# Token embedding ahead of a bidirectional Mamba block: bias products, base rows and zero products rearranged

## The diff under test

The bias products run for all tiles between the third and the fourth pixel block, and the last embedding product of a tile closes its sum. The base rows are laid out by the host as a full 128 x 5 x 192 array (480 KB) and loaded into the tile `xr`, which has no other use until the experts' stage; five pairs of TensorE passes and three PSUM banks go. VectorE scales the first batch before it takes the second batch's moments. Twelve zero products run ahead of the transposes, for twenty.

```diff
@@ -61,8 +61,8 @@
 R_LW, R_UB = 0, D
 RPAR = 2 * D
 
-T_TB, T_BASE = NP_, NP_ + D
-TROW = NP_ + 2 * D
+T_TB = NP_
+TROW = NP_ + D
 BATCHES = ((0, 1, 2), (3, 4))
 
 W_DOWN, W_XS, W_Z, W_UP, W_G = 0, 2 * BN, 2 * BN + CH, 2 * BN + 2 * CH, 2 * BN + 2 * CH + D
@@ -198,9 +198,6 @@
 
         MAIN, COPIED = (2, 4), 6
 
-        def base_at(t):
-            return ps[:, 5 + t // 2, (t % 2) * D:(t % 2 + 1) * D]
-
         MOST, LAST = 0, 1
 
         def parts_of(e):
@@ -237,7 +234,7 @@
         s_route = sem("routing_constants_loaded")
         s_tok = sem("token_rows_loaded")
         s_y = sem("embedding_in_psum")
-        s_base = sem("base_in_psum")
+        s_base = sem("base_loaded")
         s_ve = sem("variance_plus_eps")
         s_rs = sem("rstd_ready")
         s_zn = sem("normalised_tiles")
@@ -348,6 +345,7 @@
                 sp.dma_start(xT[:, k, :], a["xT"][:, k, :]).then_inc(s_px[k], 16)
                 if k == 2:
                     sp.dma_start(tokr[:], a["tokr"]).then_inc(s_tok, 16)
+            sp.dma_start(xr[:], a["base"]).then_inc(s_base, 16)
             sp.dma_start(ident[:], a["ident"]).then_inc(s_id, 16)
             sp.dma_start(xpw[:], a["xpw"]).then_inc(s_xpw, 16)
             sp.dma_start(sel0[:], a["sel0"]).then_inc(s_sel, 16)
@@ -770,11 +768,13 @@
                                                 ALU.subtract, ALU.mult))
 
             def token_scale(tiles):
-                dve.wait_ge(s_base, TILES)
+                dve.wait_ge(s_base, 16)
                 settle()
                 for t in tiles:
-                    step(V.scalar_tensor_tensor(h0[:, t, :], h0[:, t, :], rst[:, t, 0:1], base_at(t), ALU.mult, ALU.add))
+                    step(V.scalar_tensor_tensor(h0[:, t, :], h0[:, t, :], rst[:, t, 0:1], xr[:, t, :], ALU.mult, ALU.add))
                 settle()
+
+            def base_moments(tiles):
                 spread(tiles, 1, lambda t: h0[:, t, :])
                 add_eps(tiles, 1, s_ve)
 
@@ -787,12 +787,14 @@
             token_moments(early)
             dve.wait_ge(s_par, 16)
             token_centre(early)
-            token_moments(rest)
-            token_centre(rest)
             dve.wait_ge(s_rs, 1)
             token_scale(early)
+            token_moments(rest)
+            base_moments(early)
+            token_centre(rest)
             dve.wait_ge(s_rs, 2)
             token_scale(rest)
+            base_moments(rest)
             dve.wait_ge(s_rs, 3)
             normalise(early, 1, s_zn)
             dve.wait_ge(s_rs, 4)
@@ -1057,25 +1059,22 @@
             pe.wait_ge(s_idle, 1)
             keep_warm(8, 7)
 
-            def make_base(t):
-                mm(base_at(t), token_rows(t), tokr[0:2, T_BASE:T_BASE + D], start=True, stop=True).then_inc(s_base, 1)
-
             def embed(k, t):
-                mm(ps[:, t, 0:D], xT[:, k, t * P:(t + 1) * P], tokW[:, k, :], start=k == 0, stop=False)
+                return mm(ps[:, t, 0:D], xT[:, k, t * P:(t + 1) * P], tokW[:, k, :], start=k == 0, stop=k == PK - 1)
 
             for k in range(3):
                 pe.wait_ge(s_px[k], 32)
                 for t in range(TILES):
                     embed(k, t)
             pe.wait_ge(s_tok, 16)
-            for k in range(3, PK):
-                pe.wait_ge(s_px[k], 32)
+            for t in range(TILES):
+                mm(ps[:, t, 0:D], token_rows(t), tokr[0:2, T_TB:T_TB + D], start=False, stop=False)
             for t in range(TILES):
                 for k in range(3, PK):
-                    embed(k, t)
-                mm(ps[:, t, 0:D], token_rows(t), tokr[0:2, T_TB:T_TB + D], start=False, stop=True).then_inc(s_y, 1)
-            for t in range(TILES):
-                make_base(t)
+                    if t == 0:
+                        pe.wait_ge(s_px[k], 32)
+                    last = embed(k, t)
+                last.then_inc(s_y, 1)
             def transpose_tile(t, bank, ready, done):
                 pe.wait_ge(ready, t + 1)
                 for k in range(2):
@@ -1096,7 +1095,7 @@
                 last.then_inc(s_h, 1)
 
             pe.wait_ge(s_ve, 2)
-            keep_warm(20, 0)
+            keep_warm(12, 0)
             pe.wait_ge(s_id, 16)
             for t in range(3):
                 transpose_tile(t, t, s_zn, s_zt)
@@ -1468,9 +1467,10 @@
     tokr = np.zeros((2, TROW), f32)
     tokr[0, :NP_] = patch
     tokr[1, :NP_] = (np.arange(NP_) < N) & ~patch
-    tokr[0, T_TB:T_BASE] = I["L0_tok_b"]
-    tokr[0, T_BASE:] = I["L0_tok_ln_b"]
-    tokr[1, T_BASE:] = I["cls_tok"].reshape(D)
+    tokr[0, T_TB:] = I["L0_tok_b"]
+    base = np.zeros((NP_, D), f32)
+    base[tokr[0, :NP_] > 0] = I["L0_tok_ln_b"]
+    base[tokr[1, :NP_] > 0] = I["cls_tok"].reshape(D)
     chanp = np.concatenate([both("conv_w"), both("conv_b")[..., None], both("dt_b")[..., None], both("D")[..., None],
                             both("A_log")], axis=2)
     rowp = np.concatenate([I["L0_tok_ln_w"], I["L0_attn_up_b"]])[None]
@@ -1513,7 +1513,7 @@
     arrays = {
         "xT": xT.reshape(PK, P, NP_).transpose(1, 0, 2),
         "tokW": I["L0_tok_W"].T.reshape(PK, P, D).transpose(1, 0, 2),
-        "tokr": tokr,
+        "tokr": tokr, "base": base.reshape(TILES, P, D).transpose(1, 0, 2),
         "chanp": chanp, "rowp": rowp, "col96": col96, "w96": w96, "kcon": kcon,
         "xpw": xpw.reshape(CC, P, XROWS).transpose(1, 0, 2), "dtw": dtw,
         "outw": both("out_W"),
```

## The computation

```python
y = einsum("nsi,oi->nso", patchify(x), W) + b              # 16 images x 36 patches, 768 -> 192
h = (y - mean(y)) / sqrt(var(y) + 1e-5) * ln_w + ln_b      # token embedding
h = concatenate([broadcast(cls_tok), h], axis=1)           # 16 x 37 = 592 rows
z = (h - mean(h)) / sqrt(var(h) + 1e-5)
h = h + mamba_both_ways(z)         # down product, two selective scans, up product
h = h + moe(layernorm(h))          # top 2 of 8 experts, with capacity
```

## The kernel as it stood

| | before |
|---|---|
| median of 3 runs | 247.55 us (245.66 to 249.04) |
| the profiled execution's own time | 248.87 us |
| its span in the trace | 247.1 us |
| TensorE products busy | 218.6 us (88%) |
| VectorE busy | 151.3 us (61%) |
| GpSimd busy | 127.4 us (52%) |
| ScalarE busy | 116.8 us (47%) |
| mean granted clock of TensorE | 0.958 of full speed |

### Profiler output for the unedited kernel

How to read it: one execution, slowest core, us unless ns; L and a number is a source line. 1 busy time by engine, 2 the same in 40 slices (tenths; PEclk the granted TensorE clock), 3 DMA queues, 4 the chain that set the end, 5 groups by cost and what they waited for, 6 DMA issues and landing times.

```text
span 247.1 us, 3740 instructions
## 1 busy us (share of the span) xinstructions
PE 218.6 (88%) x1339; PEld 149.8 (61%) x1349; DVE 151.3 (61%) x261; ACT 116.8 (47%) x216; POOL 127.4 (52%) x111
## 2 busy tenths in 40 slices
PE   8899999899898889877898899979999999999950
PEld 4775745454554455533564466846568888888830
DVE  0048788967999899989989892475924121212010
ACT  0220367667778796876867752230533322222210
POOL 4013100047899997999998995220000154444552
PEclk9997999999999999999999999985899999999995
DMA  7999500100000000000000000020002468786422
GB/s 237 315 243 335 199 0 0 37 3 1 0 0 0 4 0 0 0 1 3 1 0 0 0 3 0 0 74 0 4 0 65 162 147 226 207 212 185 86 22 23
DMA packets 9116, 17.26 MB, mean 70 GB/s; under 512 B 1880, under 2 KB 5960, under 8 KB 9002
## 3 DMA queue, kind: packets, MB, share of 16 engines
q1 hardware_dynamic: 5770, 14.45, 18.2%
q0 software_dynamic: 1664, 1.08, 4.6%
q10 hardware_dynamic: 1664, 1.50, 2.3%
HBM read 14.99 MB, written 1.81 MB: 68 GB/s over the span
## 4 chain that ended last, share of the span: by engine, by line
PE 66%; DVE 12%; issue 8%; ACT 5%; DMA 4%; POOL 2%; SPq 1%; DVEq 0%; POOLq 0%; ACTq 0%
PE ps L1214 14%; PE ps L1381 8%; PE ps L1177 5%; PE ps L1388 5%; PE ps L1350 4%; PE ps L1395 4%; DMA xT<-xT_dram 3%; DVE xT L884 3%; PE ps L1045 3%; ACT Cs L605 2%; PE ps L1064 2%; DVE ps L875 2%; PE ps L1397 2%; PE ps L1323 2%; PE ps L1183 2%
## 5 line engine op out<-in xcount | busy, mean ns | idle before, releaser
L425 POOL TENSOR_TENSOR hc<-xT,Cs 128x592 f32<-128x592 f32 x24 | 34.5, 1439 | 27.6 <-ACT Cs L605 26.2
L884 DVE TENSOR_TENSOR_SCAN xT<-dA,ps 128x592 f32<-128x592 f32 x36 | 48.5, 1374 | 0.4
L605 ACT ACTIVATE Cs<-ps 128x592 f32<-128x592 f32 x47 | 31.1, 662 | 22.2 <-PE ps L1177 19.2
L425 POOL TENSOR_TENSOR xT<-xT,Cs 128x592 f32<-128x592 f32 x23 | 33.9, 1494 | 4.6 <-issue 3.4
L1214 PE MATMUL ps<-hc,ident 128*128 128x296 f32 x96 | 28.9, 427 | 1.1 <-POOL hc L425 1.0
L875 DVE TENSOR_TENSOR ps<-mix,ps 128x592 f32<-128x592 f32 x36 | 27.0, 769 | 4.4 <-PE ps L1177 3.2
L599 ACT ACTIVATE dA<-mix,negA 128x576 f32<-128x576 f32 x36 | 27.7, 772 | 0.8 <-DVE mix L861 0.8
L1010 DVE TENSOR_TENSOR act<-dA,ps 128x352 f32<-128x352 f32 x16 | 8.3, 521 | 32.2 <-ACT dA L687 31.8
L1214 PE MATMUL ps<-xT,ident 128*128 128x296 f32 x88 | 27.2, 431 | 0.0
L1177 PE MATMUL ps<-cparts,sel 96*128 96x512 bf16 x88 | 18.5, 291 | 6.4 <-ACT Cs L605 6.3
L411 POOL TENSOR_TENSOR rst<-veps,halfpow 128x3 f32<-128x3 f32 (+2 forms) x8 | 7.3, 912 | 28.9 <-DVE veps L755 22.5
(11 more groups left out here) (194 smaller groups left out, 368.3 us busy)
## 6 DMA issues: line engine op xcount, KB each, us to landing
w<-W_dram SPq DMA_DIRECT2D x8, 768.0 KB, 4.4
w<-W_dram SPq DMA_DIRECT2D x8, 384.0 KB, 3.5
xT<-xT_dram SPq DMA_DIRECT2D x6, 320.0 KB, 4.9
sel<-sel_dram SPq DMA_DIRECT2D x1, 1152.0 KB, 15.9
tokW<-tokW_dram ACTq DMA_DIRECT2D x6, 96.0 KB, 5.1
w<-w_dram ACTq DMA_DIRECT2D x1, 438.0 KB, 13.3
out_dram<-h SPq DMA_DIRECT2D x4, 96.0 KB
out_dram<-zrow SPq DMA_DIRECT2D x2, 132.0 KB
```

Source lines behind the costliest of these rows:

```text
L425: nc.gpsimd.tensor_tensor(hc[j], hs[j], Cs[j][:], ALU.mult).then_inc(s_hc[j], 1)
L605: nc.scalar.activation(Cs[j][:], across(COPIED), ACT.Copy).then_inc(s_Cs[j], 1)
L884: V.tensor_tensor_scan(hs[j], decayed, driven, 0.0, ALU.mult, ALU.add).then_inc(s_scan[j], 1)
```

## Forecast, written ahead of the run

Pixel transfers, TensorE and a VectorE and GpSimd chain bound the path to the first transposes in turn. Earlier, fewer zero products, less a later clock recovery, end about 2 to 3 us sooner, counted as 2.1: 245.4 us, range 243.3 to 247.4.

## Timing with the edit

New time over old: 0.9957, so close to no change.

| | before | changed |
|---|---|---|
| median of 20 executions | 246.64 us | 245.66 us |
| lowest to highest | 245.66 to 249.25 us | 245.22 to 246.23 us |
| ratio to before, 95% interval | | 0.9957 (0.9941 to 0.9973) |
| profiled execution: time, span | 248.87, 247.1 us | 245.22, 243.4 us |

The changed kernel is 1.0 us faster and its times spread much less. The two profiled executions are 3.7 us apart because each is an extreme of its kernel: that of before one of its longest, that of the changed kernel its shortest. A trace of one execution has to be placed in its kernel's spread before it is subtracted from another.

The account below looks back on a forecast made before the run.

Parts of the forecast that it names:

- The last tile 2.1 us earlier, the third 1.0 us, by bias products in the wait for pixels: Embedding on TensorE: bias products fill the 1.10 us pixel wait; about 0.5 us sticks out; base rows' 1.62 us also goes.
- Normalised tiles about 1.8 us earlier: VectorE in the front: first batch's scaling and moments no longer split by the second batch; tiles begin 1.8 us before 25.18.
- Zero products as what opens the transposes: TensorE before the first transposes: zero products run until 26.94 us; about 1 us earlier start, eight fewer save roughly 2.5 us.
- What is won in front passes through to the end: From the first transposes to the kernel's end: no end-of-kernel work changes, so the front's gain, counted 2.1 us, should remain.
- Half clock on the first transposes as the way to no gain: TensorE, idle longer, runs transposes and down products at half clock: their 3.79 us grow by up to 3 us, ending 248.4.

Follow-up runs that it names:

- second execution: The kernel before with no edit, profiled once more: median 246.92 us, ratio 1.0034 (0.9995 to 1.0073); the recorded execution took 245.21 us.

## Looking back

### Why the prediction was right, and which step of it failed

The time, 245.66 us, lies in the range and 0.3 us from the 245.4 us that was forecast, but that is in part luck. The forecast took 2.1 us off a median of three executions, 247.55 us. The median of twenty is 246.64 us and the gain 0.98 us, half of what was forecast: a start that was 0.9 us too high hid a gain that was 1.1 us too large. The front did move by about what was forecast, but only half of that reached the end.

Main cause of the gain: VectorE no longer waits for the products at the end of TensorE's queue. The kernel before (start us, us, engine, line, operation, tiles, count, idle before): the moments of the third tile and of the last, then the first scaling.

```profile
15.87 0.37 DVE L760 BATCH_NORM_STATS2 stats<-ps 128x6 f32<-128x192 f32 x1 [1.32 <-PE ps L1076]
...
19.25 0.36 DVE L760 BATCH_NORM_STATS2 stats<-ps 128x6 f32<-128x192 f32 x1 [1.22 <-PE ps L1076]
...
20.93 1.06 DVE L776 SCALAR_TENSOR_TENSOR h<-h,rst,ps 128x192 f32<-128x192 f32 x3 [0.20 <-POOL rst L411]
```

The changed kernel: the moments of the third tile, and those of the second batch, which no longer wait.

```profile
14.92 0.37 DVE L758 BATCH_NORM_STATS2 stats<-ps 128x6 f32<-128x192 f32 x1 [0.61 <-PE ps L1063]
...
18.06 0.63 DVE L758 BATCH_NORM_STATS2 stats<-ps 128x6 f32<-128x192 f32 x2
```

Behind the third tile VectorE of the kernel before waits 1.22 us for the last tile's bias product and 0.20 us for the base rows. From the third tile's moments to the normalised tiles it takes 9.31 us (15.87 to 25.18; 9.33 in a second execution), and 8.16 us in the changed kernel (14.92 to 23.08). That is 1.15 us of the 2.1 us by which the normalised tiles come earlier; the other 0.95 us (0.80 against the second execution) is the third tile itself, which the arrival of the pixels moves as well (its moments begin at 14.47 to 15.71 us in the traces with the bias products in front).

The transfer of the base rows is the part that could not be taken out alone. With the base rows formed by TensorE again and the rest as changed, VectorE waited 1.94 us for them, the same stretch took 9.94 us, and the kernel took 247.0 us, 1.0009 of the kernel before (0.9969 to 1.005). That price belongs to the new order, in which the scaling comes first. The other two parts stand in for each other: with the bias products again behind each tile the stretch took 8.16 us, since VectorE scales the first batch in the meantime, and with VectorE's old order 8.13 us, since the last tile is ready early.

- The last tile 2.1 us earlier, the third 1.0 us, by bias products in the wait for pixels: right in size. The last tile's sum closes at 16.83 instead of 19.21 us, and the third tile's moments begin at 14.92 instead of 15.87 us. But the gain does not hang on this part alone: with the bias products behind each tile again the normalised tiles began at 23.68 us and the kernel took 245.45 us.
- Normalised tiles about 1.8 us earlier, since VectorE no longer splits the first batch's work: the size was right (2.0 to 2.1 us), the reason only in part. With VectorE's old order put back alone the tiles began at 22.90 us and the kernel took 245.41 us, so with the last tile ready early the order is not needed. The prediction counted the base rows as 1.62 us of TensorE time and did not see that in the new order VectorE would wait for them there.
- Zero products as what opens the transposes, worth 2.1 to 2.5 us: this term of the sum was mis-sized. It was read off an execution in which they ran at half clock for about 3 us. In a second execution of the kernel before they ran at full clock, ended at 25.11 us, and the transposes waited for VectorE. With twelve of them and no other edit the kernel before took 1.0024 of its time (0.9982 to 1.0066). With twenty in the changed kernel they held the transposes until 26.11 us, 2.5 us later than with twelve, and the kernel still took 245.69 us. At the end their number is worth nothing that these runs can measure.
- What is won in front passes through to the end: this is the step that failed. Against the second, shorter recorded execution of the kernel before the first transposes start 1.96 us earlier (25.56 to 23.60), and both spans are 243.4 us. The lead went 140 us later, in the routing stage, where the experts are chosen. Its transposes and logits took 3.80 us there, nearly all at full clock, and 5.59 us, mostly at half clock, in the changed kernel; in the long execution of before they took 6.06 us, and the spans were 3.7 us apart. The medians, 1.0 us apart, lie between these pairs. The same happened the other way round with twenty zero products in the changed kernel: the first transposes came 2.5 us later, the routing stage took 3.97 us, and the gather behind it, which collects the experts' rows, began 0.86 us later.
- Half clock on the first transposes as the way to no gain: it did not happen, six of them took 0.91 us in the changed kernel and in the second execution of before. With zero products in TensorE's 3 us without work the changed kernel took 245.56 us, so these 3 us have no price there.

Where zero products were put among the routing stage's transposes and logits, the granted clock was 1.00 from 160 to 172 us in both kernels; without them it was 0.50 from 164 to 166 us in the changed kernel. The Trainium skill, TensorE: Matmul & The Clock Gate, section "What's actually happening", says that how busy TensorE has lately been decides between the two clocks. That agrees.

What stays open: how often each kernel meets the half clock in the routing stage. The traces are one or two executions of each kernel: that the routing stage takes back part of the gain is shown for pairs of traces, and not for the medians. The mean granted clock is known for all executions: 0.959 to 0.969 in twenty of the changed kernel, and 0.952 (span 248.8 us) to 0.982 (span 243.3 us) in 31 of the kernel before. That fits a kernel before whose end is set by where the clock falls, and a changed kernel that meets much the same clock each time; what holds the changed kernel's times within 1.0 us was not isolated. Old order, late bias and a transfer of the base rows together were not tried. Nor were base rows on TensorE with the old order and early bias products. By an estimate from the traces that have one of the two edits (last embedding product at 16.68 us, 1.92 us from there to the scaling that needs the base rows, scaling at 18.46 us with the old order) VectorE would scale at 18.60 us, 0.1 us later, and the transfer would hardly be needed.

### What to carry to other kernels

Ask of each operand of a step in a long in-order chain which queue it stands at the end of, and what the chain still has to do until it comes. The same base rows cost VectorE a wait of 0.20 us where it took the second batch first and 1.94 us where it went straight to the scaling. When a stage behind the change runs now at one clock and now at the other, take a second trace of the kernel before and compare stage by stage, or a gain in front will be read as too large or as lost. A part of a change that has a good reason still has to be put back alone. Three of the four here could be, and two of these three covered for each other, which only the waits in the trace tell. And a forecast that is taken off a median of three executions carries that median's error.

### What the runs showed of the hardware

- The clock can fall while TensorE is busy without a pause: in the changed kernel's routing stage, after 1.82 us of waiting, it was busy 2.00 of 2.00 us with small products from 162 to 164 us, and the granted clock was 0.55 there and 0.50 behind. Small products pay nearly in full: twelve logits products of eight columns took 1.25 us at full clock and 2.37 us at half clock.
- The spacing of the zero products shows the clock. In the changed kernel their weight loads start 0.43 us apart at half clock:

```profile
19.80 0.15 PEld L1047 LDWEIGHTS ps<-idle 128*128 128x128 bf16 x1 [0.28 <-issue]
20.23 0.15 PEld L1047 LDWEIGHTS ps<-idle 128*128 128x128 bf16 x1 [0.28 <-issue]
```

  and in the second execution of the kernel before twenty took 4.49 us at full clock, 0.22 each. The Trainium skill, TensorE: Matmul & The Clock Gate, section "Wait — 56ns, not 53.3ns?", gives 426.7 ns and 215.7 ns from start to start for 512 columns; these traces agree.
- Keeping one stage at full clock is no gain by itself: in the trace of the kernel before with zero products among the logits, these ran at full clock and the gather behind them at half clock, 10.72 us for 9.23. In the changed kernel with the same products the gather kept the full clock, 9.23 us.
